# A fused attention and FP4 feed-forward block: plain scores 22 slots ahead of the transposed ones, as one stream, and another order in the head

**Profiler page.** How to read it: one execution, slowest core, us unless ns; L and a number is a source line. 1 busy time by engine, 2 the same in 40 slices (tenths; PEclk the granted TensorE clock), 3 DMA queues, 4 the chain that set the end, 5 groups by cost and what they waited for, 6 DMA issues and landing times.

```text
span 1069.8 us, 16807 instructions
## 1 busy us (share of the span) xinstructions
PE 1003.3 (94%) x5705; PEld 385.6 (36%) x5705; DVE 867.7 (81%) x1209; ACT 698.3 (65%) x1369; POOL 614.8 (57%) x913
## 2 busy tenths in 40 slices
PE   2379999999999999999999999999999999999996
PEld 1123333434343343434334343434334343433333
DVE  5997989887888889788897978888898878888530
ACT  0006686676767767676777767677766767677693
POOL 5351847557483855647484664748375574845462
PEclk9977999999999999999999999999999999999999
DMA  6110111101111111101111110111111111110000
GB/s 229 62 43 34 45 39 39 55 28 54 34 57 40 41 47 31 55 30 56 42 48 40 36 57 28 50 44 55 38 38 53 29 54 34 56 40 2 12 13 32
DMA packets 36808, 48.58 MB, mean 45 GB/s; under 512 B 16497, under 2 KB 23410, under 8 KB 36722
## 3 DMA queue, kind: packets, MB, share of 16 engines
q1 hardware_dynamic: 34562, 43.56, 12.0%
q10 hardware_dynamic: 2160, 3.93, 1.0%
HBM read 33.59 MB, written 12.58 MB: 43 GB/s over the span
## 4 chain that ended last, share of the span: by engine, by line
PE 79%; DVE 12%; issue 2%; DMA 2%; ACT 2%; SPq 1%; POOL 1%; POOLq 0%; DVEq 0%
PE cps L542 21%; PE scT L530 18%; PE sc L517 18%; DVE negm L742 8%; PE misc L484 6%; PE misc L506 4%; PE misc L492 2%; PE misc L456 2%; PE misc L497 2%; DVE gt L772 1%; PE sc L530 1%; ACT probs L647 1%; PE misc L458 1%; PE misc L471 1%; PE misc L447 1%
## 5 line engine op out<-in xcount | busy, mean ns | idle before, releaser
L742 DVE TENSOR_REDUCE negm<-sc 128x2 f32<-128x1024 f32 x512 | 605.6, 1212 | 127.8 <-PE sc L517 125.6
L647 ACT ACTIVATE probs<-scT 128x512 f32<-128x512 f32 x960 | 521.5, 595 | 230.3 <-PE scT L530 225.6
L517 PE MATMUL sc<-K,Q 72*128 72x512 bf16 x1024 | 358.3, 393 | 37.4 <-DVE negm L742 19.3
L530 PE MATMUL scT<-Q,K 75*128 75x512 bf16 x960 | 366.8, 384 | 2.5 <-ACT probs L647 2.5
L542 PE MATMUL cps<-probs,V 128*32 128x512 f32 x2048 | 275.1, 609 | 0.5 <-ACT probs L647 0.5
L530 PEld LDWEIGHTS scT<-Q,K 75*128 75x128 bf16 x960 | 94.5, 98 | 243.7 <-ACT probs L647 175.3
L938 POOL TENSOR_TENSOR hh<-gt,up 128x352 f32<-128x352 f32 x64 | 59.5, 930 | 167.6 <-ACT up L631 106.0
L517 PEld LDWEIGHTS sc<-K,Q 72*128 72x128 bf16 x1024 | 99.4, 99 | 143.3 <-DVE negm L742 56.1
L927 POOL TENSOR_TENSOR hh<-hh,hmag 128x704 f32<-128x704 f32 x32 | 53.7, 1680 | 84.8 <-DVE hmag L703 84.8
L923 POOL TENSOR_TENSOR hh<-hh,hst 128x704 f32<-128x704 f32 x32 | 44.3, 1385 | 60.9 <-DVE hst L799 60.9
L542 PEld LDWEIGHTS cps<-probs,V 128*32 128x32 f32 x2048 | 40.4, 108 | 90.5 <-ACT probs L647 58.3
(11 more groups left out here) (111 smaller groups left out, 1023.0 us busy)
## 6 DMA issues: line engine op xcount, KB each, us to landing
Q<-q_scr SPq DMA_DIRECT2D x64, 288.0 KB
q_scr<-qp SPq DMA_DIRECT2D x48, 128.0 KB
K<-k_scr SPq DMA_DIRECT2D x96, 48.0 KB
rep<-d_scr SPq DMA_DIRECT2D x16, 256.0 KB, 3.2
out<-ob SPq DMA_DIRECT2D x16, 256.0 KB, 2.0
x_all<-x ACTq DMA_DIRECT2D x15, 256.0 KB, 7.4
k_scr<-kp SPq DMA_DIRECT2D x48, 32.0 KB
Q<-mrow SPq DMA_DIRECT2D x64, 12.0 KB
```

The source lines that it names most:

```text
L517: nc.tensor.matmul(sc[:, q % NS, :], Q[0:KC, par, h, t * P:t * P + P], K[0:KC, par, h // GH, :], start=True, stop=True).then_inc(s_sc, 1)
L530: nc.tensor.matmul(transposed(b, e), K[0:KM, par, g, c * P:c * P + P], Q[0:KM, par, GH * g + j, :], start=True, stop=True).then_inc(s_scT, 1)
L647: nc.scalar.activation(probs[:, e % NP, :], transposed(b, e), ACT.Exp, scale=SCALE).then_inc(s_exp, 1)
L742: nc.vector.tensor_reduce(negm[:, g, col:col + 2], sc[:, q % NS:q % NS + 2, :], AX.X, ALU.max, negate=True).then_inc(s_max, 1)
```

**Starting point.**

| what | value |
| --- | --- |
| time, median of 3 runs (lowest to highest) | 1072.78 us (1072.47 to 1073.1) |
| profiled execution | 1071.6 us, its span 1069.8 us |
| busy PE, DVE, ACT, POOL | 94%, 81%, 65%, 57% of the span |
| DMA share and rate, 0 to 10 us and 10 to 20 us | 0.79 and 0.90, 263 and 324 GB/s |
| PE busy, 20 to 50 us | 1.08, 1.86 and 5.54 us in three stretches of 10 us |
| granted clock, 60 to 70, 70 to 80, 80 to 90, 90 to 100 us | 0.93, 0.50, 0.50, 0.87 |
| PE and DVE busy, 220 to 280 us | 59.34 and 52.31 of 60 us |

**Computes.**

```python
xn = _layernorm(x, axis=-1)
x = x + _L0_attn_ref(xn, ...) + _L0_ffn_ref(xn, ...)
# attention, after the projections and the rotary step
scores = jnp.einsum('bthd,bshd->btsh', q, k) * scale
probs = jax.nn.softmax(scores, axis=2)
context = jnp.einsum('btsh,bshd->bthd', probs, v).reshape(b, t, DIM)
return context @ Wo.T + bo
# feed-forward
gate = fp4_linear(x, w_gate)
y = fp4_linear(x, w_up)
h = jax.nn.silu(gate) * y
return fp4_linear(h, w_down)
```

**Change tried.** The plain scores become one stream over all batches, 22 slots ahead of the transposed scores: body i computes the last 20 tiles of batch i and the first 44 of batch i+1. Body -1 thus has 44 tiles in place of 64, and body 15 has 20 in place of none; there the ring of four banks begins at tile 24. The units of the steady bodies keep their slots; body -1 has its own. In the head, the input loads of four batches come first (the rest follow body -2), the feed-forward's weights load from ScalarE's queue, the first keys are loaded ahead of the queries, the stores of `q` go by head group, the loads of `q` and `k` have another nesting of their repeats, and VectorE splits the first queries in place of GpSimd. The statistics of batches 4 to 15 move from the head into bodies 0 to 2, where VectorE takes the square roots itself in 16 small steps.

```diff
-FIRST, REST = slice(0, TT), slice(TT, NB * TT)
-BETWEEN, SOME = ("xnT", "k", "q", "qrot"), 4
+EARLY = 4
+GROUPS = (slice(0, TT), slice(TT, 2 * TT), slice(2 * TT, 4 * TT), slice(4 * TT, 8 * TT),
+          slice(8 * TT, NB * TT))
+STAT_SLOTS = (4, 9, 19, 21, 23, 26, 28, 30)
+ROOT_AT = {1: 3, 3: 4}
+ROOT_FIRST, ROOT_STEPS = 6, 16
+ROOT = (2.0 ** 63.5) * 0.9715
 TILES = H * TT
 NS = 4
...
+LAG = 22
+LAST_SCORES = SLOTS - LAG
...
+FIRST_UNITS = {13: ("xnT", 2, 0), 15: ("k", 2, 0), 17: ("q", 2, 0), 19: ("qrot", 2, 0),
+               21: ("mT", 1, 0), 23: ("v", 2, 0), 31: ("mT", 1, 1)}
...
+def ended(i, n):
+
+    return i == NB or (i == NB - 1 and n > LAST_SCORES)
+
...
+        def in_sc(b, e):
+
+            return last_batch(b) and e >= 2 * (LAST_SCORES + 2)
+
         def transposed(b, e):
 
-            return sc[:, e % NS, :] if last_batch(b) else scT[:, e % 2, :]
+            return sc[:, e % NS, :] if in_sc(b, e) else scT[:, e % 2, :]
 
         def gate(eng, s, v):
...
-            for dst, src in ((wkk, wkkT), (bks, bk2), (rk, rope_k), (wq, wqT), (wqr, wqrT), (bqs, bq2),
-                             (rq, rope_q), (wv, wvT), (bv, bv_rows)):
+            for dst, src in ((wkk, wkkT), (bks, bk2), (rk, rope_k)):
+                sp.dma_start(dst[:], src).then_inc(s_wk, 16)
+            for dst, src in ((wq, wqT), (wqr, wqrT), (bqs, bq2), (rq, rope_q), (wv, wvT), (bv, bv_rows)):
                 sp.dma_start(dst[:], src).then_inc(s_w, 16)
-            sp.dma_start(wf[:], w_ffn).then_inc(s_wf, 16)
+            load_x(sp, 1)
+            for b in range(2, EARLY):
+                load_x(sp, b)
             for dst, src in ((wo[:], woT), (rows[:], ctx_rows),
...
                     sp.dma_start(K[24 * j:24 * j + 24, par, 2 * half:2 * half + 2, :],
-                                 repeated(k_scr, j * 32 * S + 2 * half * S, HD, KV * S, 2 * S)
+                                 bass.AP(tensor=k_scr.tensor, offset=2 * half * S,
+                                         ap=[[KV * S, HD], [32 * S, 3], [1, 2 * S]])
                                  ).then_inc(s_k[half], 16)
 
-            def store_q(b, j):
-                sp.wait_ge(s_qp, 3 * b + j + 1)
-                sp.dma_start(q_scr[:, j, :, :], qp[:, j, :]).then_inc(s_qw, 16)
+            def store_q(b, g):
+                sp.wait_ge(s_qp, 3 * b + 3)
+                sp.dma_start(q_scr[g, :, :, :].rearrange("j r s -> r j s"),
+                             qp[32 * g:32 * g + 32, :, :]).then_inc(s_qw[g], 16)
...
             def load_q(b, par, g):
-                if g == 0:
-                    sp.wait_ge(s_qw, 3 * 16 * (b + 1))
+                sp.wait_ge(s_qw[g], 16 * (b + 1))
                 gate(sp, s_scT, TILES * (b - 2) + 16 * (g + 1))
 
                 sp.dma_start(Q[0:KC, par, GH * g:GH * g + GH, :],
-                             repeated(q_scr, g * 3 * 32 * S, 24, GH * S, GH * S)).then_inc(s_q[g], 16)
+                             repeated(q_scr, g * 3 * 32 * S, 24, GH * S, GH * S, 3)).then_inc(s_q[g], 16)
...
+                    if "S" in st:
+                        sp.wait_ge(s_kw, 3 * 16)
+                        load_k(0, 0, 0)
+                        load_k(0, 0, 1)
                     for g in range(KV):
                         gate(sp, s_q[g], 16 * (i + 2))
-                    for j in range(3):
-                        store_q(i + 2, j)
+                        store_q(i + 2, g)
                 if "C" in st:
                     load_max(i, par, 3)
                 if "A" in st:
                     load_q(i + 2, par, 0)
+                    load_q(i + 2, par, 1)
                     if "S" not in st:
...
+            def load_rest():
+                for b in range(EARLY, NB):
+                    load_x(sp, b)
+
+            iterate(sp, body, load_rest)
...
                 for n in range(0, SLOTS, 2):
-                    if "W" in st and n == SLOTS // 2:
+                    if "W" in st and n == WEIGHTS:
                         transpose_weights()
-                    for what, k in ORDER if "B" in st else LAST_ORDER:
+                    for what, k in LAST_ORDER if ended(i, n) else ORDER:
                         if what == "T" and "C" in st:
                             scoresT(i, par, 2 * n + k)
-                        if what == "s" and "B" in st and 2 * n + k >= 0:
-                            scores(i + 1, 1 - par, 2 * n + k)
+                        tile = TILES * i + 2 * (n + LAG) + k
+                        if what == "s" and 0 <= tile < NB * TILES:
+                            scores(tile // TILES, tile // TILES % 2, tile % TILES)
                         if what == "c" and "O" in st and n == 0:
                             context(i - 1, 1 - par, SLOTS // 2 - 1)
                         if what == "c" and "C" in st and n:
...
+            act.dma_start(wf[:], w_ffn).then_inc(s_wf, 16)
...
+            def split_first_q():
+
+                dve.wait_ge(taken["qrot"], 1)
+                nc.vector.tensor_tensor(qs[:, :], qc[:, :], qs[:, :], ALU.add).then_inc(s_qadd0, 1)
+                dve.wait_ge(s_qadd0, 1)
+                for j in range(3):
+                    nc.vector.tensor_scalar(qp[:, j, :], qs[:, :], 1.0, 0.0,
+                                            ALU.mult, ALU.add).then_inc(s_qp, 1)
+                    if j < 2:
+                        dve.wait_ge(s_qp, j + 1)
+                        nc.vector.tensor_tensor(qs[:, :], qs[:, :], qp[:, j, :],
+                                                ALU.subtract).then_inc(s_qr1, 1)
+                        dve.wait_ge(s_qr1, j + 1)
+
...
-                    if "B" in st and n and n % 2 == 0:
-                        maximum(i + 1, n - 1)
+                    pair = SLOTS * i + n - 1 + LAG
+                    if n % 2 == 0 and 0 <= pair < NB * SLOTS:
+                        maximum(pair // SLOTS, pair % SLOTS)
                     if "O" in st and n == 1:
                         copy_context(i - 1, 1)
                     if "C" in st and n == 17:
                         copy_context(i, 0)
                     if n % 2 and n in us and us[n][0] != "gate":
                         take(us[n])
-                    if "B" in st and n % 2:
-                        maximum(i + 1, n - 1)
+                    if n % 2 and 0 <= pair < NB * SLOTS:
+                        maximum(pair // SLOTS, pair % SLOTS)
                     if n % 2 and n - 1 in us and us[n - 1][0] == "gate":
                         take(us[n - 1])
                     if "S" in st and n == 3:
-                        dve.wait_ge(s_w, 16 * 9)
-                        dve.wait_ge(s_ones, 7)
-                    if "S" in st and n in us and us[n][0] in BETWEEN:
-                        first = REST.start + SOME * BETWEEN.index(us[n][0])
-                        statistics(range(first, first + SOME), None)
+                        weight_scales()
+                        dve.wait_ge(s_wk, 16 * 3)
+                    if "S" in st and n in us and us[n][0] == "k":
+                        weight_magic()
+                        dve.wait_ge(s_w, 16 * 6)
+                    if "S" in st and n in us and us[n][0] == "q":
+                        statistics(range(TT, 2 * TT))
+                    if "S" in st and n in us and us[n][0] == "qrot":
+                        split_first_q()
+                    if i == -1 and n == 8:
+                        statistics(range(2 * TT, EARLY * TT))
+                    if i == -1 and n == 30:
+                        invert_deviation(2)
+                    if 0 <= i < 3 and n in STAT_SLOTS:
+                        first = EARLY * TT + 2 * (len(STAT_SLOTS) * i + STAT_SLOTS.index(n))
+                        statistics(range(first, first + 2))
+                    if i in ROOT_AT and 0 <= n - ROOT_FIRST < ROOT_STEPS:
+                        root_step(ROOT_AT[i], n - ROOT_FIRST)
                     if n == 2 and "A" in st:
...
+            def first_body():
+
+                place_v(0, 0)
+                pool.wait_ge(s_xr, 1)
+                pool.wait_ge(ready["xnT"], 1)
+                quotient(flat(0), xst, s_xv)
+                split_k(1)
+                pool.wait_ge(s_xm, 1)
+                rounding(flat(0), xmag[:, :], xst, s_xt, 0, s_xq)
+                split_max(0, 0)
+                split_q(1)
+                split_max(0, 1)
+
+            scale_weights()
+            split_k(0)
+            round_weights()
+            first_body()
+            for i in range(NB + 1):
...
```

More of the change, by code:

```diff
@@ L65 @@
 EXPO, HALF = 0x7F800000, 0x00400000
+LAG = 22
+LAST_SCORES = SLOTS - LAG
+WEIGHTS = 16
 UNITS = {0: ("xqT", 0, 0), 2: ("gate", 0, 0), 4: ("up", 0, 0), 5: ("mT", 0, 2),
@@ L97, in units @@
     out = {}
-    for n, (kind, db, k) in UNITS.items():
+    for n, (kind, db, k) in (FIRST_UNITS if i == -1 else UNITS).items():
         on = STAGE[kind] in st
@@ L130, in block_kernel @@
         std_all = sb("std_all", [P, NB * TT])
+        var = sb("var", [P, 8 * TT])
```

(128 more changed lines are left out.)

**Estimate beforehand.** VectorE was taken to bound the head, with TensorE nearly always busy in bodies 0 to 14. About 22 us won in the head, less 4.8 us in the last batch and 1 to 2 us for statistics, gave about 16 us: 1057 us, range 1047 to 1069.

**Outcome.** New time over old: 1.0054, so slower.

The change made the kernel slower: 1077.98 us (median of 5 runs, 1077.3 to 1079.22) against 1072.47 us for the kernel before beside it, a ratio of 1.0054 with a 95% interval of 1.0039 to 1.0068, some 5.5 to 5.8 us. The profiled execution has a span of 1076.8 us, 7.0 us above that of before.

The account below looks back on a forecast made before the run.

Parts of the forecast that it names:

- The head, 22 us earlier: Before transposed scores: ten maxima leave (about 12 us), second batch's normalisation moves (3.7 us), first score 7 us earlier; about 22 us.
- 7 us estimated: In the head: first plain score some 7 us earlier, by fewer competing loads, early keys and VectorE splitting the queries.
- Nothing large can come: Bodies 0 to 14, 61.5 us each: no large effect, as TensorE is nearly always busy and each keeps 64 plain scores.
- The statistics, 1 to 2 us: Bodies 0 to 2: the statistics moved there load VectorE and cost perhaps 1 to 2 us.
- The last batch, 4.8 us paid back: Last batch: its 20 plain scores cost 20/64 of the difference between 46.1 and 61.5 us, 4.8 us.
- The strongest way to the other side, 1079 us: Every body: shorter lead makes TensorE wait for last groups' maxima, 1.5 us in each of 15, 22 us back; slower 0.11.

**Why the prediction was wrong.**

The kernel was forecast to gain 16 us (1057 us) and lost 5.5 us (1078 us). The main cause is one swap in GpSimd's order: the split of the next batch's first maxima moved behind the rounding of the inputs, so that a GpSimd addition of 1.55 us runs while VectorE does its second step on `hmag`. That step (on the numbers by whose addition GpSimd later rounds the feed-forward's hidden block) grew from 0.53 to 1.48 us in bodies 0 to 13, and the context copy, TensorE's context matmuls and the next maxima came later by it. The swap alone, made in the kernel before, took that from 1072.74 to 1092.35 us. One wait added to the changed kernel, which holds the rounding back until VectorE has copied the context, took it from 1.0054 to 0.9847 of the time of the kernel before (1077.98 to 1056.0 us), about 22 us. Some 15 us of this are 14 bodies that became 1.06 us shorter each; some 7 us are a further fall in bodies 1, 3 and 4, whose stretches at half clock (6.8, 6.8 and 3.4 us) were gone with it.

- **The head, 22 us earlier: right in size.** Transposed scores start at 61.75 us in place of 84.72 us, 23.0 us earlier; the first plain score came 6.1 us earlier, against 7 us estimated. One part of the reasoning was off: that VectorE splits the first queries was counted as a gain, but the split took it 9.1 us (from 16.99 to 26.06 us), where GpSimd had taken 5.9 us. The first three of its steps are stretched too, to 2.23, 2.65 and 2.46 us, while GpSimd rounds the weights; once that is done, the same kinds of step take 0.43 and 0.69 us.
- **"Nothing large can come" from the bodies between, since TensorE is nearly always busy in them: this step failed.** Every quiet steady body went from 61.5 to 62.6 us. Over a whole body TensorE is the busiest engine, but from about 14 to 41 us of it VectorE runs with hardly a gap (0.6 us in all), and TensorE waits for its maxima and its copy: up to the 40th transposed tile of a steady body TensorE was idle for 1.7 us in place of 0.7 us. A VectorE step that gets longer in that stretch can lengthen the body: 0.95 us on `hmag` gave 1.1 us. The swap in GpSimd's order is part of the change, though the description of the change and the cut of its diff leave it out, and the prediction did not look at which VectorE steps it would bring GpSimd's addition beside. Two more of GpSimd's steps changed places in the steady body (the split of the last group's maxima and the masking of the context); with the wait in place a body took 61.55 us in spite of them.
- **The statistics, 1 to 2 us: too little, above all for the root steps that came with them (the 16 small steps in which VectorE takes the square roots).** Body 2, with statistics alone, took 62.9 us beside 62.6 us. In body 0 they may have cost more: with the wait until the copied context it still took 61.6 us, 2.1 us more than before, lost in its last 24 tiles, where VectorE, with 3.8 us of statistics, was busy for 19.2 of 20.4 us (16.1 of 18.2 us before). No run moved the statistics, so this is not shown. Bodies 1 and 3, with 16 root steps each, took 68.5 and 67.6 us. The steps sum to 7.2 us in body 1, as some meet GpSimd (up to 1.41 us for 16 elements); they stand in VectorE's dense stretch; and each of the two bodies held 6.8 us at half clock, 1.2 GHz. A stretch of 3.4 us at that level cost 1.5 us where it stood by itself (body 4 of the changed kernel: 64.1 us). About half of the 5 to 6 us over a steady body went with the half clock: with the wait and the steps where they were, 2.9 and 2.2 us were left. With the wait, and the 16 steps moved to slots 4, 6 and 26, in the last of which VectorE idles for 2.5 us, bodies 1 and 3 took 62.0 and 61.6 us and the kernel 1052.05 us.
- **The last batch, 4.8 us paid back: too much.** Body 15 took 2.6 us more, and body 14 took 3.1 us less than before. Some 1.5 us of the latter are the clock, as body 14 of the kernel before held 3.4 us at half clock and that of the changed kernel none; 2.5 us came at its end, behind tile 60, where the kernel before waits for the last maxima before its ring of four banks starts.
- **The strongest way to the other side, 1079 us: the right time by another cause.** It put 1.5 us a body on the shorter lead, with TensorE waiting for the maxima of the last two groups. With the lead kept at 22 slots and the step on `hmag` back at 0.53 us by the wait, steady bodies took 61.55 us, as with 32 slots: there the lead costs nothing that the runs show, and that 1079 us lay near the measured 1078 us was chance. The lead bears on the order all the same: the next batch's first maxima now end some 40 us into a body, so their split, left ahead of a rounding that begins at 34 us, would hold that back by some 6 us (not tried); without the split the rounding moves into its place.

With the wait and the moved root steps the kernel takes 1052.05 us, 5 us below the forecast. That it comes out lower still is owed to the end, where bodies 14 and 15 and what follows took 0.6 us less than before, not 4.8 us more. What the sum left out was which steps of the two engines run beside each other.

**What to carry to other kernels.**

The order on an engine off the critical path can set the durations on it, as GpSimd's did here for VectorE: before changing GpSimd's order, list which VectorE steps each long GpSimd step will run beside, and whether those are reductions (1.21 us beside GpSimd or not, here) or steps like a tensor with scalars or with a second SBUF input, which here took up to some seven times their own time (0.20 to 1.41 us). Read such steps by least, median and greatest duration, not by their mean. A wait that holds the long step back until the VectorE step is done can be enough, but look at the step that comes next. And a high busy share of an engine over a body does not say that it bounds every part of it; small steps belong in the slots in which their engine idles, not spread evenly.

**What the runs showed of the hardware.**

- A VectorE step can be much longer beside a long GpSimd step, here called a collision: a sum of two inputs of 16 elements took 0.17 to 0.20 us beside GpSimd steps of some 0.2 us and 1.41 us beside one of 1.68 us; reciprocals of 16 or 32 elements, with one input, stayed at 0.22 to 0.35 us wherever they stood.
- A collision removed can return at the next step: with GpSimd's addition held until VectorE's step on `hmag` had ended, the feed-forward's gate step on VectorE rose from 0.99 to 1.51 us, and 0.45 of 1.1 us a body were won; a start of the addition 0.6 us later, behind the context copy, won nearly all of it (61.55 us a body, 61.5 us before), with the gate step at 0.75 us.
- Kernels with a VectorE step of 1.48 or 1.51 us by such a collision in every steady body showed stretches of 3.4 us at half clock, 1.5 us lost each, in some of otherwise equal bodies: body 4 of the changed kernel, bodies 6 and 13 with the addition held only until the step on `hmag` had ended, bodies 3, 8 and 13 of the kernel before with the swap alone. The kernel before and the one with the addition held until the context copy had none between the head and body 14. Why only some bodies are hit is open.
